# RWKV and SwiGLU block on one core: the next tile's first gate pieces ahead of the down product, receptance in the key's bank, the row rounded ahead of the second half

**Trace summary.** How to read it: one execution, slowest core, us unless ns; L and a number is a source line. 1 busy time by engine, 2 the same in 40 slices (tenths; PEclk the granted TensorE clock), 3 DMA queues, 4 the chain that set the end, 5 groups by cost and what they waited for, 6 DMA issues and landing times.

```text
span 2345.7 us, 51740 instructions
## 1 busy us (share of the span) xinstructions
PE 2156.2 (92%) x14272; PEld 1403.3 (60%) x14272; DVE 2103.3 (90%) x3304; ACT 1335.4 (57%) x2790; POOL 1293.2 (55%) x1872
## 2 busy tenths in 40 slices
PE   4423799999999999999999999999999999999977
PEld 1313566666666666666666666666666666666643
DVE  7974799999999999999999999999999999999855
ACT  3546566656666566665566655665656666566211
POOL 6724555556555565555655556655566555565331
PEclk9656899999999999999999999999999999999998
DMA  6401022222223222322222222322222232222221
GB/s 175 167 2 44 25 51 62 62 68 58 53 62 80 58 51 52 80 62 62 48 55 77 66 57 52 72 61 63 62 48 73 56 63 62 69 57 47 53 48 43
DMA packets 302456, 146.93 MB, mean 63 GB/s; under 512 B 266928, under 2 KB 266928, under 8 KB 301112
## 3 DMA queue, kind: packets, MB, share of 16 engines
q1 hardware_dynamic: 295200, 143.01, 25.2%
q10 hardware_dynamic: 6944, 0.29, 0.2%
HBM read 63.47 MB, written 16.86 MB: 34 GB/s over the span
## 4 chain that ended last, share of the span: by engine, by line
PE 86%; DVE 2%; issue 2%; POOL 1%; ACT 1%; DMA 0%; SPq 0%; POOLq 0%; DVEq 0%; ACTq 0%
PE bank L1118 60%; PE bank L1206 19%; PE bank L1134 7%; PE bank L264 1%; DMA h2T<-h2l 0%; POOL rw L836 0%; ACT before L287 0%; DVE tq L353 0%; DVE h2l L360 0%; DVE amax L345 0%; POOL mixed L813 0%; ACT mixed L287 0%; DVE num L1089 0%; DVE h L351 0%; DVE nq L355 0%
## 5 line engine op out<-in xcount | busy, mean ns | idle before, releaser
L1118 PE MATMUL bank<-w_gu,xT 128*128 128x352 f16 x6144 | 929.6, 313 | 14.2 <-DMA xT<-hxl 10.6
L1118 PEld LDWEIGHTS bank<-w_gu,xT 128*128 128x128 f16 x6144 | 600.0, 98 | 343.0 <-DMA xT<-hxl 11.0
L1118 PE MATMUL bank<-mixed,w_pr 128*128 128x256 f16 x4608 | 515.5, 273 | 12.6 <-POOL mixed L813 12.4
L1118 PEld LDWEIGHTS bank<-mixed,w_pr 128*128 128x128 f16 x4608 | 450.7, 98 | 80.7 <-ACT mixed L894 12.8
L1206 PE MATMUL bank<-w_dn,h2T 128*128 128x512 f16 x2112 | 474.5, 384 | 24.2 <-DMA h2T<-h2l 19.1
L1206 PEld LDWEIGHTS bank<-w_dn,h2T 128*128 128x128 f16 x2112 | 207.4, 99 | 267.7 <-DMA h2T<-h2l 22.2
L901 ACT ACTIVATE sg<-bank 128x352 f32<-128x352 f32 x256 | 118.5, 463 | 322.0 <-PE bank L1118 321.1
L365 ACT ACTIVATE sq<-h 128x704 bf16<-128x704 f32 (+1 forms) x143 | 110.9, 776 | 320.1 <-DVE h L351 319.9
L388 POOL TENSOR_SCALAR st<-st 128x1 f32<-128x1 f32 x128 | 118.6, 926 | 302.8 <-DVE st L384 299.7
L287 ACT ACTIVATE before<-bank,a_before 128x128 f32<-128x128 f32 x768 | 274.6, 480 | 16.2 <-ACT before L280 12.8
L287 ACT ACTIVATE mixed<-bank,a_now 128x128 f32<-128x128 f32 x768 | 277.9, 550 | 0.0
(11 more groups left out here) (117 smaller groups left out, 3140.5 us busy)
## 6 DMA issues: line engine op xcount, KB each, us to landing
xa<-in_L_attn_x_dram SPq DMA_DIRECT2D x64, 256.0 KB, 2.7
x<-in_L_attn_x_dram SPq DMA_DIRECT2D x64, 256.0 KB, 2.8
out_dram<-x SPq DMA_DIRECT2D x64, 256.0 KB, 2.0
tab<-mod_dram SPq DMA_DIRECT2D x8, 1024.0 KB, 4.6
h2T<-h2l SPq DMA_TRANSPOSE x256, 2.7
x<-in_L_wmod_dram SPq DMA_DIRECT2D x3, 1024.0 KB, 5.1
mixed<-in_L_wmod_dram SPq DMA_DIRECT2D x3, 1024.0 KB, 6.1
mixed<-in_L_ffn_w_down_dram SPq DMA_DIRECT2D x4, 704.0 KB, 6.1
```

The lines of the kernel that those rows point to most:

```text
L1118: last = nc.tensor.matmul(out, left[k][a], right[k][b], start=(k == 0 and i == 0), stop=(k == n - 1 and i == 2))
```

**Starting point.**

| | busy us | share of the span |
|---|---|---|
| TensorE matmuls | 2156.2 | 92% |
| VectorE | 2103.3 | 90% |
| ScalarE | 1335.4 | 57% |
| GpSimd | 1293.2 | 55% |

**Task.**

```python
h = _layernorm(x) * (1 + ca) + sa
k_in = h * mix_k + shifted(h) * (1 - mix_k)          # v_in, r_in in the same way
k, v, r = k_in @ Wk.T, v_in @ Wv.T, sigmoid(r_in @ Wr.T)
for t: e = exp(time_first + k_t); out_t = (num + e * v_t) / (den + e)
       num, den = td * num + exp(k_t) * v_t, td * den + exp(k_t)
x = x + ga * ((r * wkv) @ Wo.T + bo)
h = _layernorm(x) * (1 + cb) + sb
gate, y = fp4_linear(h, w_gate), fp4_linear(h, w_up)  # 512 -> 1408 each
x = x + gb * fp4_linear(silu(gate) * y, w_down)       # 1408 -> 512
# fp4_linear: scale = max|block| / 6, then the nearest of 0, .5, 1, 1.5, 2, 3, 4, 6
```

**Change tried.** TensorE makes pieces 0 and 1 of tile g+1 between the transpose and the down product of g; its step then begins with pieces 2 and 3. Receptance goes to bank 4, which the key has used, and waits for the key's Exp. On VectorE the row's last four rounding operations (`qx(5)` to `qx(8)`) move from behind the attention residual to ahead of `gated(g, 3)`, and the eviction `fin` of the down product before moves from the head of the step to behind `qx(4)`. The DMA queue issues the transpose of `xT` earlier; ScalarE and GpSimd have their order changed to match.

```diff
@@ -105,7 +105,7 @@
         bank = [ctx.enter_context(nc.psum_tensor(f"bank{i}", [P, 512], F32)) for i in range(8)]
         bank16 = [b[:, :].bitcast(F16) for b in bank]
-        ps_k, ps_v, ps_r, ps_o, ps_t = bank[4], bank[5], bank[0], bank[6], bank[7]
+        ps_k, ps_v, ps_r, ps_o, ps_t = bank[4], bank[5], bank[4], bank[6], bank[7]
         ps_inv = [ps_t[:, n * NBH:(n + 1) * NBH] for n in range(3)]
@@ -787,17 +787,17 @@
                                                        ).then_inc(ht_in[part], 16)
                     transposes(0, 0, 5)
+                    if runs(n):
+                        if runs(g):
+
+                            sp.wait_ge(gu_t, nth(sp, gu_t, g))
+                        sp.wait_ge(xq_v, nth(sp, xq_v, n))
+                        sp.dma_start_transpose(xT[:, :, :, :].rearrange("p a k n -> p (a k) n"),
+                                               hxl[:, :, :].rearrange("p a n -> p (a n)")).then_inc(xt_in, 16)
                     if runs(o):
                         sp.wait_ge(fin_p, nth(sp, fin_p, o))
                         sp.dma_start(tile_of(ot, o), x2[:, o[1] % 4, :]).then_inc(stored[o[1] % 4], 16)
                     transposes(1, 5, IC)
-                    if runs(n):
-                        if runs(g):
-
-                            sp.wait_ge(gu_t, nth(sp, gu_t, g))
-                        sp.wait_ge(xq_v, nth(sp, xq_v, n))
-                        sp.dma_start_transpose(xT[:, :, :, :].rearrange("p a k n -> p (a k) n"),
-                                               hxl[:, :, :].rearrange("p a n -> p (a n)")).then_inc(xt_in, 16)
                 each_step(sp, step)
                 for s in stored:
                     sp.wait_ge(s, 16 * TILES // len(stored))
@@ -835,8 +835,6 @@
                         pool.wait_ge(rwh_s, nth(pool, rwh_s, p3))
                         nc.gpsimd.tensor_tensor(rw[:, cp, 1, oc:oc + 2, :], th[:, :, :], rw[:, cp, 0, oc:oc + 2, :],
                                                 ALU.subtract).then_inc(rwl_p, 1)
-                    if runs(q):
-                        ln1_factors(pool, q)
                     if runs(later(g, 5)):
                         low_inputs(later(g, 5), (0, 1, 2))
                     if runs(g):
@@ -845,6 +843,8 @@
                     if runs(n):
                         pool.wait_ge(xq_v, nth(pool, xq_v, n, 1))
                         scale_parts(pool, NB, 2, SQ, xq_p, lambda k: count(xq_p, n, k))
+                    if runs(q):
+                        ln1_factors(pool, q)
                     if runs(n2):
                         if runs(g):
@@ -910,6 +910,7 @@
                     n, n2, p3, p4, n5, q = (later(g, k) for k in (1, 2, 3, 4, 5, 6))
                     if runs(g):
                         silu(g, 0)
+                        silu(g, 1)
                     if runs(p3):
                         cp, oc = (p3[1] // 2) % 2, 2 * (p3[1] % 2)
@@ -917,27 +918,26 @@
                             act.wait_ge(o_t, nth(act, o_t, (t, 2 * (p3[1] // 2) - 3)))
                         act.wait_ge(wkv_v, nth(act, wkv_v, p3))
                         nc.scalar.copy(rw[:, cp, 0, oc:oc + 2, :], th[:, :, :]).then_inc(rwh_s, 1)
-                    if runs(g):
-                        silu(g, 1)
                     if runs(n5):
                         high_inputs(n5, (0, 1, 2))
                     if runs(g):
+                        square_half(g, 0)
                         silu(g, 2)
-                        square_half(g, 0)
-                    if runs(q):
-                        ln1_normal(act, q)
                     if runs(n):
                         act.wait_ge(xq_v, nth(act, xq_v, n, 4))
                         square(sqx[:, :], hx[:, :]).then_inc(xq_s, 1)
                     if runs(g):
                         silu(g, 3)
-                        square_half(g, 1)
+                    if runs(q):
+                        ln1_normal(act, q)
                     if runs(p4):
                         if past(later(p4, -1)):
                             act.wait_ge(wkv_v, nth(act, wkv_v, later(p4, -1)))
                         act.wait_ge(kvr_t, nth(act, kvr_t, p4, 1))
                         nc.scalar.activation(ek[:, :, :], both(ps_k), ACT.Exp, scale=1.0 / (SX * SW)).then_inc(exp_s, 1)
+                    if runs(g):
+                        square_half(g, 1)
                     if runs(p4):
                         if past(later(p4, -1)):
                             act.wait_ge(rwl_p, nth(act, rwl_p, later(p4, -1)))
@@ -981,22 +981,14 @@
                         quantise(dve, k, hx[:, :], hx[:, :], sqx, NB, 2, hxl[:, 0, :], hxl[:, 1, :],
                                  xq_v, lambda k: count(xq_v, n, k), pairs=True, inv_ps=ps_inv[2], ready=lambda: dve.wait_ge(xq_p, nth(dve, xq_p, n)))
-                    if runs(o):
-
-                        dve.wait_ge(dn_t, nth(dve, dn_t, o))
-                        if past(later(o, -1)):
-                            dve.wait_ge(fin_p, nth(dve, fin_p, later(o, -1)))
-                        dve.wait_ge(gb_in, (t + (o[1] // SEQ + 1)) * 16)
-                        nc.vector.scalar_tensor_tensor(fin[:, :], ps_o[:, :], 1.0 / (SQ * SW), tab[:, 4, :],
-                                                       ALU.mult, ALU.mult).then_inc(fin_v, 1)
                     if runs(g):
                         gated(g, 0)
+                        gated(g, 1)
                     if runs(q):
                         ln1_stats(dve, q)
                     if runs(n5):
                         mix(n5)
                     if runs(g):
-                        gated(g, 1)
                         if runs(n5):
                             dve.wait_ge(hT_s, nth(dve, hT_s, n5))
@@ -1009,17 +1001,34 @@
                             dve.wait_ge(hT_s, nth(dve, hT_s, n5))
                         for k in range(1, 5):
                             qx(k)
+                    if runs(o):
+
+                        dve.wait_ge(dn_t, nth(dve, dn_t, o))
+                        if past(later(o, -1)):
+                            dve.wait_ge(fin_p, nth(dve, fin_p, later(o, -1)))
+                        dve.wait_ge(gb_in, (t + (o[1] // SEQ + 1)) * 16)
+                        nc.vector.scalar_tensor_tensor(fin[:, :], ps_o[:, :], 1.0 / (SQ * SW), tab[:, 4, :],
+                                                       ALU.mult, ALU.mult).then_inc(fin_v, 1)
                     if runs(g):
                         dve.wait_ge(hq_s, nth(dve, hq_s, g, 1))
+                        gated(g, 2)
                         q0(5)
                         q0(6)
-                        gated(g, 2)
                         if past(later(g, -1)):
                             for s in ht_in:
                                 dve.wait_ge(s, nth(dve, s, later(g, -1)))
                         q0(7)
                         q0(8)
+                    if runs(n):
+                        dve.wait_ge(xq_s, nth(dve, xq_s, n))
+                        qx(5)
+                        qx(6)
+                        if past(later(n, -1)):
+                            dve.wait_ge(xt_in, nth(dve, xt_in, later(n, -1)))
+                        qx(7)
+                        qx(8)
+                    if runs(g):
                         gated(g, 3)
                         dve.wait_ge(h2_v, nth(dve, h2_v, g, 4))
                         for k in range(1, 5):
@@ -1043,14 +1052,6 @@
                             dve.wait_ge(o_p, nth(dve, o_p, later(n2, -1)))
                         nc.vector.bn_stats(st2[:, 0:6], x2[:, n2[1] % 4, :]).then_inc(o_v, 1)
                         aggregate(dve, st2, o_v, count(o_v, n2, 3))
-                    if runs(n):
-                        dve.wait_ge(xq_s, nth(dve, xq_s, n))
-                        qx(5)
-                        qx(6)
-                        if past(later(n, -1)):
-                            dve.wait_ge(xt_in, nth(dve, xt_in, later(n, -1)))
-                        qx(7)
-                        qx(8)
                     if runs(p4):
                         wkv_product(p4)
                         for k in range(2):
@@ -1137,10 +1138,14 @@
                 def gate_and_up(g, i):
+
                     if i >= 2:
                         pe.wait_ge(sg_s, nth(pe, sg_s, g, i - 1))
                         pe.wait_ge(h2_v, nth(pe, h2_v, g, i - 1))
+                    elif past(later(g, -1)):
+                        pe.wait_ge(sg_s, nth(pe, sg_s, later(g, -1), i + 3))
+                        pe.wait_ge(h2_v, nth(pe, h2_v, later(g, -1), i + 3))
                     at = (i // 2) * HALF + (i % 2) * PIECE
                     for w in range(2):
                         last = products(bank[2 * (i % 2) + w][:, 0:PIECE],
@@ -1150,17 +1155,10 @@
                 def step(g):
                     t, j = g
-                    n, q = later(g, 2), later(g, 6)
-                    if runs(g):
-                        pe.wait_ge(xt_in, nth(pe, xt_in, g))
-
```

(30 more changed lines are left out.)

**Effect.** Slower: a run takes 3.8% more time than it did.

The changed kernel takes 2433.38 us (median of 4 runs, 2430.60 to 2434.13) against 2345.04 for the kernel before beside it: 1.0375 times as long (95% interval 1.0357 to 1.0393), 88 us slower. Its profiled execution took 2433.05 us with a span of 2431.4, 85.7 us more than the span before.

The account below looks back on a forecast made before the run. The prediction took TensorE to set the pace, with gains only outside the steady part: 2345.8 less 17 us in the last tiles and 2 at the start gives 2327 us, between 2318 and 2341.

Parts of the forecast that it names:

- just enough room: Steady tiles: VectorE, at 378 of 400 us, was expected to have just enough room, with the down product's eviction some 9 us later.
- The steady part: In the middle 400 us TensorE is busy 399.85 at full clock, so a new order can win nothing, only lose.
- The rival that was named: VectorE has no room; the output projection waits 1 us for the eviction in some 58 tiles: 2385 us; slower: chance 0.13.
- the eviction end 0.45 us ahead of the projection: Steady tile: the down product's eviction ends near 1227.5; the output projection that overwrites its bank starts at 1227.95.
- the Exp fits into the value's 2.7 us: Steady part: receptance waits only for an Exp that can run during the value's 2.7 us.
- The gain of 2 us from an earlier first `xT`: At the start: the row's rounding, now ahead of the attention residual, brings the first xT perhaps 2 us sooner.
- The last tiles: First three of the last four tiles: 23.4 us idle or at lower clock, of which 17 would be won.
- The wait for the one xT buffer: Third of the last four tiles: the next tile's pieces must wait about 3 us for xT's transposed reload.
- a filler that waits: Last tiles: the next tile's two gate pieces, 7.24 us, fill most of the wait ahead of the down product.

**Why the prediction was wrong.**

It forecast 2327 us, between 2318 and 2341, and gave faster by over 0.2% a chance of 0.80. The kernel takes 2433.38, against 2345.04 for the kernel before beside it.

**The main cause.** The step that failed was that VectorE, at 378 of 400 us busy, would have just enough room for its new order. It took for granted that every operation lasts as long at its new place as at its old one. The change moved the row's last four roundings to right behind the first half's, which is just when GpSimd, released by the first half, adds the bias to x (128 x 512, fp32). The row's last multiply meets this addition and takes 1495 ns instead of 419. VectorE was nearly full before, so 1.08 us more made an ordinary tile 33.37 us instead of 32.33. With GpSimd's addition held back until the row was rounded, and nothing else changed, the multiply took 418 ns, an ordinary tile 32.33 us and the kernel 2368.16 us: 65.2 of the 88 us. Moving the row alone in the old kernel made two of its operations 1.8 us longer and the kernel 211 us slower, waits of TensorE and a lower clock behind them included; holding the addition back there as well took 162 of the 211 us away.

**How the overlap works, as far as the rows show it.** The lengthened operations of VectorE (the multiply, and in the kernel with the row moved alone a scalar_tensor_tensor) have both tensor inputs in SBUF and end 0.3 to 0.6 us after GpSimd's addition has; the gated product, with one input in PSUM, and the reduction, with one input, ran against the same kind of addition in 0.51 and 0.89 us, their usual times. The kernel before ran both additions beside just such operations. The Trainium skill, SBUF — State Buffer, section "Who interferes with whom", states it as a rule: a VectorE instruction with two SBUF inputs contends with a GpSimd instruction that reads SBUF, and a reduction on trn2 never does. The trace agrees, with 1495 against 419 ns on the one side and 0.89 us unchanged on the other. It looks like blocking and not like sharing, though no run separates the two: the multiply lasted through the whole rest of the addition, 1.2 us, and then 0.3 us, about its usual time.

**The steady part.** The prediction said that a new order could win nothing there and only lose. That was right, but it priced the danger at 1 us a tile and gave slower a chance of only 0.13. TensorE was busy for 399.85 of 400 us and VectorE had less than 2 us a tile of idle time, most of it short gaps between dependent operations and not slack. The loss was 73.6 us over 58 tiles, 1.27 us each; with GpSimd's addition held back 12.2 us of it was left.

**The rival that was named.** It said that VectorE might have no room, and that the output projection would then wait 1 us in each of 58 tiles for the late eviction of the down product, for 2385 us. So it named the engine and the wait rightly, but gave no reason for the lack of room and was 48 us too low. The wait came, 0.78 us in most tiles. It was where VectorE's lateness was felt and not its cause: with the eviction moved up again the wait was gone and the kernel took 2473.65 us, as VectorE then waited for the down product and receptance for the key's Exp. Holding GpSimd's addition back, at the same late place of the eviction, brought the wait for it down from 33.5 to 3.9 us in 1600. The prediction had the eviction end 0.45 us ahead of the projection (its own 9 us of delay would give 0.2). In a steady tile without the overlap it was 0.15 us:

```profile
1213.40 0.68 DVE L1012 SCALAR_TENSOR_TENSOR fin<-bank,tab 128x512 f32<-128x512 f32 x1
...
1214.23 2.75 PE L1137 MATMUL bank<-w_pr,rw 128*128 128x512 f16 x12
```

**Receptance and the key's bank.** The prediction held that the Exp fits into the value's 2.7 us. In the steady tiles of the changed kernel it does: no wait for it is listed between 400 and 2000 us. At the start it doesn't. There the Exp stands on ScalarE behind the casts of the next row and behind a normalisation that waited 4.01 and 4.92 us for its factors from GpSimd, which the change had put behind other work. TensorE stood 12.1 and 12.55 us in front of receptance. With receptance in its old bank in the steps before the first gated tile the kernel took 2422.28 us, 11.1 less.

**The start.** The gain of 2 us from an earlier first `xT` had the wrong sign: the first gate piece began at 280.40 us instead of 270.69, and by the output projection of step 1 the kernel was 14.5 us behind. Of these the shared bank accounts for 11 to 12 us, by the kernel with receptance in its old bank there.

**The last tiles.** 17 us were to be won; 2.3 were. The term was mis-sized in two ways. The wait for the one xT buffer was put at 3 us in the third of the last four tiles; it came in three of them, since the reload needs both the last gate piece, which no longer has the projections behind it, and the row, two of whose operations met GpSimd's addition in the first two of these tiles (1.64 and 1.31 us). Timeline of TensorE in the changed kernel:

```profile
2319.16 2.75 PE L1135 MATMUL bank<-w_pr,rw 128*128 128x512 f16 x12
2327.08 9.32 PE L1119 MATMUL bank<-w_gu,xT 128*128 128x352 f16 x48 [5.16 <-DMA xT<-hxl]
...
2350.52 2.75 PE L1135 MATMUL bank<-w_pr,rw 128*128 128x512 f16 x12
2358.32 9.01 PE L1119 MATMUL bank<-w_gu,xT 128*128 128x352 f16 x48 [5.05 <-DMA xT<-hxl]
...
2387.46 9.85 PE L1119 MATMUL bank<-w_gu,xT 128*128 128x352 f16 x48 [5.84 <-DMA xT<-hxl]
```

And a filler that waits costs more than its wait: behind each of these three idle spells the 48 matmuls took 9.0 to 9.9 us and not 7.32. The granted clock between 2327.0 and 2336.3 us was 0.78, a mean of the levels of 1.2 and 2.4 GHz, after TensorE had been idle for 5 us. With the addition held back and receptance in its old bank at the start (2357.05 us) the waits for xT were 3.27, 3.25 and 5.84 us, so the 3 us that were put down once came twice and a longer one with them, and the end gave 9.1 us: from the output projection of step 59 to the end of the last down product 132.6 us instead of 141.7. So the idea had a gain in it, a little over half of what was predicted.

**What stays open.** With both these edits the profiled span is still 7.6 us above that of before (2353.3 and 2345.7). The rows put 3.7 of loss at the start, 13.0 in the 58 steady tiles and 9.1 of gain at the end. Most of the 13.0 stand in one tile of eight: six such tiles take 34.4 to 34.9 us instead of 32.8 to 33.5, 9.6 us more in all. There TensorE waits 1.4 us for a gated product and 0.7 us for the eviction on average (8.4 and 3.9 us in 1600), which it didn't do before. Just ahead VectorE stands some 2.5 us for something that the profile doesn't name, in the changed order in front of the gated product and in the old one in front of the eviction (15.2 and 15.4 us in 1600). Which part of the new order on the three other engines makes them wasn't tried.

**What to carry to other kernels.**

When an operation moves on VectorE, look at what GpSimd runs at the new place and not only at whether VectorE has time: an operation with two SBUF inputs beside a GpSimd operation of 1.3 us cost 1.08 us a tile here, and one more wait on GpSimd, which was half idle, won 65 us back. Where a wait turns up on the busiest engine, hold back or shorten what makes its releaser late before moving the releaser: the eviction moved up cost 40 us more. Judge a bank's reuse and a prefetch in the filling and draining steps by themselves, as slack of the steady tiles isn't there.

**What the runs showed of the hardware that wasn't expected.**

- A 128 x 512 fp16 multiply on VectorE with two SBUF inputs took 1495 ns beside a GpSimd addition of two fp32 SBUF tensors and 418 ns without it; a scalar_tensor_tensor with two SBUF inputs took 1639 instead of 692. GpSimd's additions grew too, from 1272 and 1286 to 1377 and 1465 ns in the changed kernel, and to 1347 and 1725 ns in the kernel with the row moved alone.
- The effect depends on offsets of tenths of a microsecond. The multiply by the high scale, 0.34 us ahead of its twin, was undisturbed at 426 ns in the changed kernel; with the addition released earlier, in the kernel with the row moved alone, it was the high one that took 1288 ns and the low one 412; with the eviction moved up neither was touched.
- After 5 us of idle time in the last tiles the granted clock was 0.78 over the next 9.3 us; after the steady tiles' waits of 0.8 us it stayed at 1.00. In between it went either way: behind waits of 3.25 and 3.27 us the 48 gate matmuls took 9.01 and 7.33 us in one and the same kernel, and in the kernel with the row moved alone waits of 1.95 to 2.0 us were followed by 18 matmuls in 4.06 us in most tiles and in 5.75 us in some.
